# Attention in passes over ranges of keys, projections issued in quarters, scores issued per key block

**Trace summary.** How to read it: one execution, slowest core, us unless ns; L and a number is a source line. 1 busy time by engine, 2 the same in 40 slices (tenths; PEclk the granted TensorE clock), 3 DMA queues, 4 the chain that set the end, 5 groups by cost and what they waited for, 6 DMA issues and landing times. The chain is left out here.

```text
span 2542.6 us, 66148 instructions; the slowest of 8 cores (2506.9 to 2542.6 us)
## 1 busy us (share of the span) xinstructions
PE 2115.9 (83%) x28296; PEld 1446.1 (57%) x28304; DVE 1144.6 (45%) x2058; ACT 1567.1 (62%) x1942; POOL 364.6 (14%) x522
## 2 busy tenths in 40 slices
PE   3588586998998999999877777739899999999970
PEld 1234343544454454555444444429799999999970
DVE  4557567624455353444301110256355446445536
ACT  0015461886885878888799999605455565555540
POOL 2211112111012010110300000041311111111105
PEclk9799899999999999999999999959899999999995
DMA  9957867437344363334452222148798888888879
GB/s 166 191 151 230 200 179 226 113 116 161 97 133 132 106 150 115 106 106 145 123 146 78 77 76 77 51 129 133 148 149 143 143 148 146 142 143 145 136 238 314
DMA packets 151185, 362.65 MB, mean 143 GB/s; under 512 B 32496, under 2 KB 47216, under 8 KB 148720
## 3 DMA queue, kind: packets, MB, share of 16 engines
q0 software_dynamic: 72128, 189.57, 38.6%
q1 hardware_dynamic: 78768, 168.86, 22.0%
HBM read 412.66 MB, written 71.57 MB: 190 GB/s over the span
## 5 line engine op out<-in xcount | busy, mean ns | idle before, releaser
L1090 ACT ACTIVATE prob<-ps 128x1024 bf16<-128x1024 f32 (+3 forms) x1024 | 820.4, 921 | 108.6 <-PE ps L898 93.9
L898 PE MATMUL ps<-qsl,kseg 64*128 64x512 bf16 (+3 forms) x2560 | 414.7, 356 | 105.4 <-ACT prob L1090 88.5
L1414 DVE TENSOR_TENSOR hid<-hid,ps 128x1024 bf16<-128x1024 bf16 x256 | 312.6, 1221 | 319.2 <-ACT hid L1112 319.2
L1112 ACT ACTIVATE hid<-ps 128x1024 bf16<-128x1024 f32 x256 | 262.2, 1024 | 274.0 <-PE ps L1019 274.0
L918 PEld LDWEIGHTS ps<-vseg,prob 128*128 128x128 bf16 x8704 | 307.2, 98 | 151.3 <-issue 117.8
L918 PE MATMUL ps<-vseg,prob 128*128 128x65 bf16 x8704 | 374.8, 195 | 7.7 <-issue 4.9
L1223 DVE TENSOR_TENSOR prob<-prob,mask_sb 128x256 bf16<-128x256 bf16 x512 | 138.8, 287 | 459.2 <-ACT prob L1090 453.4
L898 PEld LDWEIGHTS ps<-qsl,kseg 64*128 64x128 bf16 x2560 | 115.6, 93 | 362.5 <-ACT prob L1090 179.6
L1090 ACT ACTIVATE prob<-ps,rate 128x1024 bf16<-128x1024 f32 (+1 forms) x256 | 262.8, 1086 | 83.4 <-PE ps L898 73.5
L845 PE MATMUL ps<-xb,wk_sb 128*128 128x512 bf16 x1024 | 261.2, 392 | 41.4 <-DVE rot_sb L1206 17.2
L1013 PE MATMUL ps<-xtm,ring 128*128 128x0 bf16 x4096 | 275.1, 221 | 23.2 <-DVE xtm L1396 13.2
(11 more groups left out here) (159 smaller groups left out, 1429.0 us busy)
## 6 DMA issues: line engine op xcount, KB each, us to landing
ring<-wuvy POOLq DMA_DIRECT2D x192, 512.0 KB, 6.3
vseg<-v_scr SPq DMA_DIRECT2D x160, 260.0 KB, 3.7
kseg<-k_scr SPq DMA_DIRECT2D x160, 256.0 KB, 3.2
xs<-xr SPq DMA_DIRECT2D x64, 512.0 KB, 6.1
v_scr<-vsb POOLq DMA_DIRECT2D x32, 520.0 KB, 4.8
xb<-xt POOLq DMA_DIRECT2D x16, 1024.0 KB, 22.4
k_scr<-rot_sb POOLq DMA_DIRECT2D x128, 128.0 KB
x<-xr SPq DMA_DIRECT2D x16, 512.0 KB, 4.5
```

The source lines that it names most:

```text
L898: m = pe.matmul(pS[h][:, hd, cols(u)], kseg[64 * hd:64 * (hd + 1), s % NKV, k0:k0 + 128], qsl[64 * hd:64 * (hd + 1), P % NQS, cols(u)])
L1090: a.activation(out, pS[h][:, :, cols(u)], AF.Exp, scale=scale).then_inc(S["a_exp"], 1)
L1112: a.activation(hid[:, c, h, :, :], ps[2 * (v % 2)][:, :, :], AF.Silu).then_inc(S["a_si"], 1)
L1414: v.tensor_tensor(part, part, ps[2 * (u % 2) + 1][:, :, :], ALU.mult).then_inc(S["d_h"], 1)
```

**Old kernel.**

| what | value |
|---|---|
| time, median of 3 runs | 2,551.76 us (2,548.72 to 2,668.24) |
| span of the profiled execution, slowest core (3) | 2,542.6 us |
| spans of the 8 cores | 2,506.9 to 2,542.6 us |
| TensorE matmul busy | 2,115.9 us (83%) |
| ScalarE busy | 1,567.1 us (62%) |
| VectorE busy | 1,144.6 us (45%) |
| exponentials of keys (L1090) | 1,280, busy 1,083.2 us in the two largest groups |
| mean granted TensorE clock, core 3 | 0.945 |

**Task.**

```python
def _L0_attn_ref(x, Wq, Wk, Wv, lat_k, lat_v, W_lk, W_lv, W_out):
    q = rope((x @ Wq) by heads); k = rope((x @ Wk) by heads); v = (x @ Wv) by heads   # 16 heads of 64
    k_full = concat([k, lat_k @ W_lk]); v_full = concat([v, lat_v @ W_lv])             # 8 latents
    page_end = jnp.minimum((tpos // P + 1) * P, T)                                     # P = 16
    mask_real = tpos[None, :] < page_end[:, None]                                      # latents always seen
    attn = softmax(where(mask, q @ k_full / 8, -inf))
    return (attn @ v_full) @ W_out

# x: (2, 8192, 1024), float32
x = x + _L0_attn_ref(_layernorm(x), ...)
x = x + _L0_ffn_ref(_layernorm(x), ...)      # 8 experts, the best 2 of each token, inner width 2048
```

**Change tried.**

- A chain is now (query group, pair of heads, range of key segments of 1,024 keys). Seven passes replace the four groups: groups 3 and 2 first run over key segments 0 and 1, after group 0; group 1 runs whole; then group 3 over segments 2 and 3, group 2 over 2 to 5 (its end), group 3 over 4 to 7 (its end). That makes 56 chains. The sums of a chain that is not the last of its output go through a new tile (`partial`) to memory (`part_scr`), and are loaded and added at the next chain of that output.
- All queries are projected right after the first four token tiles, in the order of groups 0, 3, 2, 1, from a tile of their own (`xq_sb`) with a table of their own; a query matmul has 512 columns instead of 128. The output weights take the place of the query weights and are loaded after the last query projection.
- A projection is issued in four pieces of two matmuls instead of two of four. Scores and the products with the values are scheduled and waited for per key block instead of per two.
- The scheduler's lags and durations are others; on TensorE the next score goes first when its time has come, and another piece goes ahead only if it ends at most 400 ns after that time.

```diff
+PASSES = [(0, 0, 2), (3, 0, 2), (2, 0, 2), (1, 0, 4), (3, 2, 4), (2, 2, 6), (3, 4, 8)]
+QORDER = [0, 3, 2, 1]
+CHAINS = [(i_, p_, j0_, j1_) for i_, j0_, j1_ in PASSES for p_ in range(NPAIR)]
+FIRST = [c[2] == 0 for c in CHAINS]
+FINAL = [c[3] == 2 * c[0] + 2 for c in CHAINS]
+CHAIN_OF = {c[:2]: n for n, c in enumerate(CHAINS) if FINAL[n]}
+FINAL_OF = {n: 8 * c[0] + c[1] for n, c in enumerate(CHAINS) if FINAL[n]}
+assert sorted(FINAL_OF.values()) == list(FINAL_OF.values())
...
+for c_, (i_, p_, j0_, j1_) in enumerate(CHAINS):
+    for k_ in range(4 * j0_, 4 * j1_):
+        if FINAL[c_] and p_ % 4 == 0 and k_ == 4 * j1_ - 1:
+            UNITS.append(("lat", c_, 0))
+        UNITS.append(("key", c_, 2 * k_))
...
+PARTS = [c for c in range(len(CHAINS)) if not (FIRST[c] and FINAL[c])]
+PARTN = {c: n for n, c in enumerate(PARTS)}
+PART_BEFORE = {c: next((d for d in reversed(PARTS[:PARTN[c]]) if CHAINS[d][:2] == CHAINS[c][:2]), None) for c in PARTS}
+
+OPENING = [("WL", 0, 0), ("XL", 0), ("WL", 2, 0), ("XQ", 0), ("WL", 1, 0), ("XL", 1), ("XL", 2), ("XL", 3), ("WL", 0, 1), ("WL", 2, 1),
+           ("LL",), ("WL", 1, 1)]
...
+        name = (kind, *key)
+        count = piece_count(name)
+        for n in range(count):
+            put((*name, n), "PE", ns / count, *(after if n == 0 else [((*name, n - 1), 0)]))
+        put(evac, evac_engine, evac_ns, ((*name, count - 1), 230), *more)
+        evict[name] = evac
...
+    rq(0)
+    rb(0), rb(1)
+    kq(0, 0)
+    qq(0, 0)
+    vv(0, 0)
+    kq(1, 0)
+    vv(1, 0)
+    rb(2), rb(3)
+    for a in (2, 3):
+        kq(a, 0)
+        vv(a, 0)
+    for a in range(4):
+        kq(a, 1)
+    qq(0, 1)
+    latents()
+    for a in range(4):
+        kq(a, 2)
+    qq(0, 2)
+    for a in range(4):
+        vv(a, 1)
+    for a in range(4):
+        kq(a, 3)
+    qq(0, 3)
+    for i in QORDER[1:]:
+        rq(i)
+        for g in range(4):
+            qq(i, g)
+    for ts in GROUPS:
+        tiles(ts)
...
-        put(("S", u), "PE", len(HALVES[u]) * n * 0.42, *cost)
-        for h in HALVES[u]:
...
+            if slot[h] is not None:
+                cost.append((slot[h], 338))
+            if previous:
+                cost.append((previous, 0))
+            previous = ("S", u, h)
+            put(previous, "PE", n / 2.4 + 5, *cost)
...
-                more = [(("A", KEYU[KEYN[u] - NPB]), 100)]
-            put(("E", u, h), "ACT", ns + (100 if kind == "key" and (kb + h) // 4 < NRAW else 0), (("S", u), -1 if HALVES[u] == (0, 1) and h == 0 else 120), *more)
-            before[h] = ("E", u, h)
+                more = [(("A", KEYU[KEYN[u] - NPB], h), 220)]
+            raw = 93 if kind == "key" and (kb + h) // 4 < NRAW else 0
+            put(("E", u, h), "ACT", n * 1.667 + 59 + raw, (previous, 213), *more)
+            slot[h] = ("E", u, h)
...
+            for h in (0, 1):
+                after = [(("M", u, h), 200) if kb >= 16 * i else (("E", u, h), 338)]
+                if h == 1:
+                    after.append((("A", u, 0), 0))
+                elif KEYN[u]:
+                    after.append((("A", KEYU[KEYN[u] - 1], 1), 0))
+                if kb == 8 * j0 and c and h == 0:
...
+                put(("A", u, h), "PE", (2 * (n // 128) + (8 if final and h else 0)) * 29.8, *after)
...
+                    if turn <= now:
+                        best = (0, nxt)
+                    else:
+                        room = turn + SLACK - now
+                        for x in ready[e]:
+                            if x[0] == "S":
+                                continue
+                            if at[x] > now:
+                                continue
+                            if x[:-1] in evict:
+                                if x[-1] == 0:
+                                    if going is not None or bank[fills % 2] is not None and bank[fills % 2] > now or partner not in (None, x[:-1]):
+                                        continue
+                                elif going != x[:-1]:
+                                    continue
+                            if job[x][1] + (96 if mode == "S" else 0) > room and x[0] not in ("N",):
+                                continue
+                            if best is None or rank[x] < best[0]:
+                                best = (rank[x], x)
...
+                elif kind == "PL":
+                    c = x[1]
+                    old = part_old[c]
+                    if old is not None and FINAL[old]:
+                        sp.wait_ge(S["d_att"], nth["AD", old])
+                    elif old is not None:
+                        sp.wait_ge(S[f"st_pt{part_slot[old]}"], 16 * stores_of[old])
+                    before = PART_BEFORE[c]
+                    sp.wait_ge(S[f"st_pt{part_slot[before]}"], 16 * stores_of[before])
+                    sp.dma_start(out=partial[:, part_slot[c], :, :], in_=part_scr[part_row[c], :, :, :]).then_inc(S[f"ld_pt{part_slot[c]}"], 16)
+                elif kind == "PS":
+                    c = x[1]
+                    sp.wait_ge(S["d_acc"], nth["AC", c])
+                    sp.dma_start(out=part_scr[part_row[c], :, :, :], in_=partial[:, part_slot[c], :, :]).then_inc(S[f"st_pt{part_slot[c]}"], 16)
...
-                    first = ("QP", i, gq, s)
-                    if kind == "QP":
+                    if piece == 0:
                         pe.wait_ge(S["d_cm"], nth["CE", 2, gq // 2])
-                        for n in range(4):
-                            pe.wait_ge(S[f"ld_x{n}"], 16 * (i + 1))
-                    for n in range(4):
-                        if kind == "QP" and n >= 2 or kind == "QP+" and n < 2:
-                            continue
-                        for kc in range(NCH):
-                            m = pe.matmul(fbank(first)[:, 128 * n:128 * (n + 1)], wq_sb[:, kc, 256 * gq + 128 * s:256 * gq + 128 * (s + 1)],
-                                          xb[:, n, kc, 0:128], start=kc == 0, stop=kc == 7)
-                    if kind == "QP+":
+                        pe.wait_ge(S["ld_xq"], 16 * (QORDER.index(i) + 1))
+                    for kc in chunk:
+                        m = pe.matmul(fbank(x), wq_sb[:, kc, 256 * gq + 128 * s:256 * gq + 128 * (s + 1)], xq_sb[:, kc, :],
+                                      start=kc == 0, stop=kc == 7)
+                    if ends:
                         m.then_inc(S["p_q"], 1)
...
+                    u, h = x[1:]
...
+                    if slot_before[u, h] is not None:
+                        pe.wait_ge(S["a_exp"], nth[slot_before[u, h]])
...
-                    for h in HALVES[u]:
-                        if slot_before[u, h] is not None:
-                            pe.wait_ge(S["a_exp"], nth[slot_before[u, h]])
...
-                            k0 = 128 * ((kb + h) % 8)
-                            for hd in range(2):
-                                m = pe.matmul(pS[h][:, hd, cols(u)], kseg[64 * hd:64 * (hd + 1), s % NKV, k0:k0 + 128],
-                                              qsl[64 * hd:64 * (hd + 1), P % NQS, cols(u)])
-                        m.then_inc(S["p_s"], 1)
+                        s = seg_of(u)
+                        k0 = 128 * ((kb + h) % 8)
+                        for hd in range(2):
+                            m = pe.matmul(pS[h][:, hd, cols(u)], kseg[64 * hd:64 * (hd + 1), s % NKV, k0:k0 + 128],
+                                          qsl[64 * hd:64 * (hd + 1), c % NQS, cols(u)])
+                    m.then_inc(S["p_s"], 1)
...
-                    for h in (0, 1):
-                        if kb >= 16 * i:
-                            pe.wait_ge(S["d_mask"], nth["M", u, h])
-                        else:
-                            pe.wait_ge(S["a_exp"], nth["E", u, h])
-                        for hd in range(2):
-                            for qb in range(first_col(u) // 128, 4):
-                                m = pe.matmul(pA[:, qb // 2, 130 * (qb % 2) + 65 * hd:130 * (qb % 2) + 65 * (hd + 1)],
-                                              prob[:, slot, h, hd, 128 * qb:128 * (qb + 1)], vseg[:, s % NKV, (kb + h) % 8, 65 * hd:65 * (hd + 1)],
-                                              start=kb + h == 0 and hd == 0 and qb % 2 == 0, stop=False, skip_group_check=True)
+                    if kb >= 16 * i:
+                        pe.wait_ge(S["d_mask"], nth["M", u, h])
+                    else:
+                        pe.wait_ge(S["a_exp"], nth["E", u, h])
+                    for hd in range(2):
+                        for qb in range(first_col(u) // 128, 4):
+                            m = pe.matmul(pA[:, qb // 2, 130 * (qb % 2) + 65 * hd:130 * (qb % 2) + 65 * (hd + 1)],
+                                          prob[:, slot, h, hd, 128 * qb:128 * (qb + 1)], vseg[:, s % NKV, (kb + h) % 8, 65 * hd:65 * (hd + 1)],
+                                          start=kb + h == 8 * j0 and hd == 0 and qb % 2 == 0, stop=False, skip_group_check=True)
...
```

(135 more changed lines are left out.)

544 lines of the change are left out of this document (284 added, 260 removed), and 2 rows, old and new, of the table SEMS.

**Outcome.** New time over old: 0.9772, so faster.

The changed kernel takes 2,487.68 us, median of 4 runs (2,482.61 to 2,490.14), beside 2,550.24 us for the kernel before, median of 4 (2,541.26 to 2,668.24): a ratio of 0.9772, 95% interval 0.9749 to 0.9794. The profiled execution spans 2,480.8 us on its slowest core, again core 3, beside 2,542.6 us.

What follows compares the result with a forecast made beforehand. TensorE and ScalarE share one schedule over the first 1,634 us, neither full throughout. Gains 45 + 50 + 10 less 48 make 57 us, with gap filling 70 us: 2,482 us forecast, range 2,415 to 2,545 us.

Steps and rivals of the forecast that it cites:

- 105 us less idle time: TensorE idle time in attention: gains of 45 us at the end, 50 from 190 to 635 us, 10 after it.
- 13 us in a lump for scores that wait for one bank alone: Attention: a score waiting for one bank alone lets fills into gaps, raising the forecast gain from 57 to 70 us.
- Half of the last 91 us stays idle, because the last pass has 256 exponentials instead of 512: End of attention: TensorE near full until little but the last pass is left; 45 us of idle time gained.
- 50 us of the 77 us idle between 190 and 635 us come back: TensorE from 190 to 635 us: queries projected first recover 50 us, including from one 29 us query-slice wait.
- The finer alternation costs 48 us of TensorE's busy time: Attention scores: 512-column matmuls go from 171 to 199 ns, two per exponential over some 850 exponentials, costing 48 us.
- The strongest way to the other side, 2,560 us, is a double cost of alternation: TensorE: weight-side gaps at every change make twice 48 us, with a few late partial sums 2,560 us; slower 0.09.
- The partial sums are hidden: Attention: partial sums are short loads and stores that the chains ahead hide; no cost in the sum.

**Why the prediction came out right, and which of its steps did not hold.**

**The main cause.** Attention shares one schedule between TensorE and ScalarE, and projections are what TensorE does while ScalarE takes exponentials. The passes take early keys for two later query groups first, so that exponentials are there early; the small, or fine, pieces are projections in pieces of two matmuls instead of four, and scores and value products scheduled per key block instead of per two. The change spreads the projections over nearly all of the exponentials. Before, the last projection ran at 1,264 us and 367 us of attention followed at ScalarE's pace with TensorE idle for 91 of them; after, projections last until 1,503 us and 68 us follow, with 10 us idle. Over attention TensorE's idle time fell from 276 to 161 us and its busy time rose from 1,355 to 1,410 us, which makes the 60 us by which attention ended earlier. Running the groups one after the other again, with all else as changed, took 2,594.67 us instead of 2,487.68 us; taking back the fine pieces alone took 2,569.95 us. The kernel before took 2,549 us beside both. Neither part alone beats it, as the rest of the change costs time: with passes and small pieces both taken back, 2.7%. Counted from there, the passes alone gain 2.0 points, the small pieces alone 1.0, and both together 4.9. The passes supply early exponentials, and the small pieces let a score through in time, so that ScalarE takes them.

**The size, 2,482 us forecast and 2,487.68 measured.** The forecast was 105 us less idle time against 48 us more busy time, plus 13 us in a lump for scores that wait for one bank alone. Measured were 115 us and 55 us. But the 115 us were made up otherwise: 5 us up to 190 us, where nothing was forecast, 29 instead of 50 from 190 to 635 us, 8 instead of 10 from there to 1,271 us, and 73 instead of 45 behind it. That one term was too small by about as much as another was too large is luck, and so is much of the agreement to 6 us. The way it works, idle time of TensorE filled by projections that are left for later, was right.

**"Half of the last 91 us stays idle, because the last pass has 256 exponentials instead of 512": missed.** It assumed that the projections would be used up when the last pass began. They went on well into it. Of the 91 us idle at the end 16 stayed (300 us less 284.3 from 1,271 us on), a gain of 75 instead of 45 (73 where the stage before ends at 1,631 us, as in the sum above). A tail is as long as the exponentials left when the last projection is done, not as long as the last pass; the last start of a projection in the trace tells it.

**"50 us of the 77 us idle between 190 and 635 us come back": too much.** 48 us stayed (445 less 397.1), a gain of 29. The forecast had read 29 us in this stretch as one wait for a query slice. It was two waits of the latents' scores, 29.4 us together, with a longest one of 23.1. They fell to a single one of 10.6 us, so the early queries did there what was said of them. The longest waits of TensorE between 190 and 635 us after the change (us in total, times, longest):

```profile
PE ps L1036 <- DVE rot_sb L1379: 10.7, 2, 6.2
PE ps L1058 <- DMA qsl<-q_scr: 10.6, 1, 10.6
PE ps L1064 <- ACT prob L1266: 8.0, 7, 4.9
PE ps L1016 <- DVE rot_sb L1379: 7.9, 3, 5.1
PE ps L1026 <- DVE rot_sb L1379: 3.9, 2, 2.3
```

Projections of keys, values and queries wait 22.5 us there (10.7 + 7.9 + 3.9) for the rotation (`rot_sb`) on VectorE to free their bank. Before, such waits made some 9 us; the forecast had not counted that they grow. The last query projection is at 529 us now, so the queries of all groups are rotated in that stretch; that this is what lengthened the waits was not tried.

**"The finer alternation costs 48 us of TensorE's busy time": near in size, but its return was missed.** With scores and value products scheduled per two key blocks again, TensorE's busy time up to the end of attention was 1,340 us instead of 1,410: 69 us between the slowest cores, and 58 us on core 1 of both. Over 1,280 exponentials that is 46 to 54 ns each, where the forecast had 56 ns for each of 850. The forecast priced the scores only. That run put back the value products as well, so how the cost divides between the two is not shown. By groups, a 512-column score matmul counts 157 ns there (112.3/716) and 197 ns in the changed kernel (146.3/744). For the value products, 8 matmuls per key block of 512 queries, it is 42 ns (137.4/3,248) and 52 ns (178.0/3,439). The lines, of 635 to 1,160 us, with pairs:

```profile
L1088 PE MATMUL ps<-vseg,prob 128*128 128x65 bf16 x3248 | 137.4, 194 | 2.7 <-issue 2.7
...
L1068 PE MATMUL ps<-qsl,kseg 64*128 64x512 bf16 x716 | 112.3, 385 | 12.1 <-ACT prob L1270 12.0
```

and in the changed kernel:

```profile
L1084 PE MATMUL ps<-vseg,prob 128*128 128x65 bf16 x3439 | 178.0, 195 | 6.1 <-DVE prob L1396 3.8 <-issue 2.3
L1064 PE MATMUL ps<-qsl,kseg 64*128 64x512 bf16 x744 | 146.3, 391 | 11.3 <-issue 6.8 <-ACT prob L1266 3.8
```

Scores contract over 64 rows, projections and value products over 128. The Trainium skill, TensorEngine Tiling (Array Packing), Key Properties, says of such changes: "Changing tiling mode (not just tile) drains the TensorE". The 69 us agree with that in direction; no run here measured the drain by itself.

But the prediction booked the fine pieces as a cost with 13 us in return, and gave the whole gain in idle time to the passes and the early queries. Without the small pieces the passes took 27 us off TensorE's idle time up to the end of attention (311 to 284 us on core 1), with them 61 (219 to 158). And scores and value products per key block alone gave back 93 us of idle time (254 to 161 us), where the forecast had 13. With pairs the kernel took 2,511.55 us, 0.9% more than the changed kernel, in spite of 69 us less work on TensorE, as ScalarE waited 200 us for scores instead of 126. With projections in pieces of 4 matmuls, and an overrun of 1,000 ns allowed, it took 2,533.08 us, 1.7% more, at the same busy time of TensorE, and ScalarE waited 213 us. That the piece's size does this was shown by the run that left the pieces small and raised only the allowed overrun from 400 to 1,000 ns: 2,486.9 us, no measurable difference.

**"The strongest way to the other side, 2,560 us, is a double cost of alternation": not what threatened.** Cost of alternation was 55 to 69 us and not 96. What would have led there is the loss of the small pieces: passes with coarse pieces took 2,569.95 us.

**"The partial sums are hidden": held as far as the trace shows.** They are 24 stores and 24 loads, and the waits of TensorE between 190 and 1,600 us name no partial sum. With projections in pieces of 4 matmuls, value products waited 9.2 us for VectorE's copies of them. Their cost was not tried alone.

**What the sum did not see.** With passes and fine pieces both taken back, the kernel stood 2.7% above the kernel before. With the scheduler's shorter lags of before (120 ns instead of 200 to 338 ns) put back as well, 0.2% were left on the cores with a granted clock of 0.95 and 0.7% on those with 0.92, on another chip. So the new lags cost most of the 2.7% where pieces are coarse. Whether they cost time in the changed kernel stays open; a kernel with passes, small pieces and the old lags was not run. Projecting all queries early was not separated from the later load of the output weights and from other durations of the scheduler; together they make the 0.2 to 0.7%.

**What to carry to other kernels.**

Where one engine's work fills the gaps of another's, find in the trace where the filler runs out: the stretch behind its last instruction, here 367 us with TensorE idle for 91 of them, is the price, and it shortens if the paced work is made available earlier and the filler is held back. The two go together: early work that does not get its turn brings less (2.0 points here with large pieces, 3.9 with small ones), and the size of the filler's pieces decides about the turn. More busy time on an engine can be worth buying if it shortens the other engine's waits, so a split of work is to be priced on both.

**What the runs showed of the hardware that was not expected.**

The same 8,704 value matmuls of 65 columns, with the same median duration of about 193 ns each, count 374.8 us of TensorE's busy time as a group before and 451.3 us after, and the 1,024 key projection matmuls 261.2 and 295.6 us, while the union over all groups rose by only 55 us. After the change these two groups with the values' (292.5) and the scores' (453.2) add up to 1,493 us, more than the 1,410 us in which the engine was busy at all up to the end of attention. So groups overlap in the records where kinds of work alternate, and the overlap is counted in each. A stretch of the changed kernel shows it (start us, length us): each entry begins before the one above has ended, 900.02 before 899.71 + 0.38 = 900.09.

```profile
899.71 0.38 PE L1016 MATMUL ps<-xb,wk_sb 128*128 128x512 bf16 x1
900.02 0.34 PE L1064 MATMUL ps<-qsl,kseg 64*128 64x384 bf16 x2
900.29 0.60 PE L1084 MATMUL ps<-vseg,prob 128*128 128x65 bf16 x14
900.83 0.34 PE L1064 MATMUL ps<-qsl,kseg 64*128 64x384 bf16 x2
```

The ends of matmuls in the profile are modelled, so the length of one overlap is no measurement. For the cost of alternation the engine's busy time in a window is the number to take; the growth of the groups (77, 34, 32 and 38 us for value products, keys, values and scores) adds up to 181 us, more than three times as much.
